# Two joins in a four-stage kernel: the preparation of the first attention, and the passage to the last layer

## The diff under test

It has two parts.

The preparation block of `xattn0` is gone, and its work stands in the attention's block. x's first tile is loaded first and its statistics are taken by VectorE (`bn_stats`), not by ScalarE's sums; the first tails are taken by VectorE, not GpSimd. The turn of Wo, the folding of Wv, the second tile's statistics and the gates stand in the steps of batch 0. The raw weights lie in memory that the batch loop fills later. The loads of x's later tiles and of the later layers' small weights are spread over the batches.

In the passage the loads of LoRA's factors and W are spread over the steps from LAST-6 to LAST-1, each group behind that step's move. The turn of LoRA's B stands in the middle of the last weighing. The last pair's division, variance, root and addition to x are done inside the last layer's block, where the W tiles go through four PSUM slots in turn, with the turn of tile j ahead of the products of tile j-2.

The diff, cut to its core:

```diff
+        def first_stats(dve):
+            st, six = ins[:, 0], env["stats"][:]
+            dve.wait_ge(x_loaded[0], 16)
+            for h in range(2):
+                dve.bn_stats(six[:, 6 * h:6 * h + 6], X[:, 0, 512 * h:512 * h + 512]).then_inc(first_sums, 1)
+            dve.wait_ge(first_sums, 2)
+            dve.bn_aggr(st[:, 1:3], six).then_inc(S["in_square"], 1)
+            dve.wait_ge(S["in_square"], 1)
+            dve.tensor_scalar(st[:, 1:2], st[:, 1:2], -1.0, None, ALU.mult).then_inc(S["in_mean"], 1)
...
-        with ExitStack() as w:
...
-            @block.scalar
-            def _(act):
-                act.wait_ge(turned, 1)
-                act.activation(wq[0][:], work_ps[0][:, 0], ACT.Copy).then_inc(head_done, 1)
-                act.wait_ge(turned, 2)
-                act.activation(paired_rows(wk[0][:]), block_rows(work_ps[0][:, 1]), ACT.Copy).then_inc(head_done, 1)
-                row_sums(act, 0, first_junk[:])
-                row_root(act, 0)
-                act.wait_ge(b_done, 1)
-                act.activation(by_parity(bvo[:]), b_rows, ACT.Copy).then_inc(head_done, 1)
-                row_sums(act, 1, first_junk[:])
-                row_root(act, 1)
-                norm_x(act, 0)
-                act.wait_ge(g_loaded, 32)
-                act.activation(tg[:, 4:8], tg[:, 0:4], ACT.Tanh).then_inc(gates_done, 1)
-                act.activation(env["warm"][:], ident[:, 0:1], ACT.Exp).then_inc(S["warmed"], 1)
...
+            load_x(0)
+            sp.dma_start(q_raw[:], env["L0_xattn_Wq"].rearrange("(j p) c -> p j c", p=P)).then_inc(q_loaded, 16)
+            sp.dma_start(cx[:], env["ctx_dram"][0]).then_inc(S["ctx_loaded"], 16)
+            sp.dma_start(k_raw[:], env["L0_xattn_Wk"].rearrange("(j p) c -> p j c", p=P)).then_inc(k_loaded, 16)
+            sp.dma_start(o_raw[:], env["L0_xattn_Wo"]).then_inc(o_loaded, 16)
+            sp.dma_start(v_raw[:], env["L0_xattn_Wv"].rearrange("(j p) c -> p j c", p=P)).then_inc(v_loaded, 16)
+            load_x(1)
+            sp.dma_start(tg[:, 0:2], env["g_xattn"].unsqueeze(0).broadcast_to([P, 2])).then_inc(g_loaded, 16)
+            sp.dma_start(tg[:, 2:4], env["g_ffn"].unsqueeze(0).broadcast_to([P, 2])).then_inc(g_loaded, 16)
+            sp.dma_start(bo_row[:], env["L0_xattn_bo"].unsqueeze(0).broadcast_to([P, P])).then_inc(bias_loaded, 16)
+            sp.dma_start(gate_g[:, 0:1], env["L0_xattn_g"].rearrange("a p b -> p (a b)")).then_inc(bias_loaded, 16)
+            load_x(2)
             for b in range(NB):
                 if b:
                     move_queries(b - 1, 1)
                 if b + 1 < NB:
                     load_ctx(b + 1)
                 move_queries(b, 0)
+                for later in (2 * b + 3, 2 * b + 4):
+                    if later < NB:
+                        load_x(later)
+                if b == 7:
+                    load_lora(sp, env, 0)
+                if b == 8:
+                    load_second_weights()
...
+            def fold_values():
+                pe.wait_ge(v_loaded, 16)
+                pe.wait_ge(o_copied, 1)
+                for h in range(HEADS):
+                    lo = DIM_HEAD * (h % 2)
+                    rows = slice(lo, lo + DIM_HEAD)
+                    mm = pe.matmul(acc_ps[:, h % 2, (h // 2) * P:(h // 2 + 1) * P], v_raw[rows, h // 2, :],
+                                   o_turn[rows, h // 2, :], start=True, stop=True)
+                mm.then_inc(b_done, 1)
+            pe.wait_ge(ident_ready, 1)
+            turn_weights(q_raw[:].rearrange("p j c -> p (j c)"), work_ps[0][:, 0], q_loaded)
             turn_ctx(0)
+            turn_weights(k_raw[:].rearrange("p j c -> p (j c)"), work_ps[0][:, 1], k_loaded)
...
+                    if b == 0 and i == 0:
+                        pe.wait_ge(tail_done, 1)
                     queries(b, i)
+                    if b == 0 and i == 0:
+                        pe.wait_ge(tail_done, 2)
                     if i == 0:
                         pe.wait_ge(S["c_tail"], b + 1)
                         wait(pe, S["m_diag"], 2 * b)
                     keys(b, i)
+                    if b == 0 and i == 0:
+                        turn_weights(o_raw[:], acc_ps[:, 0], o_loaded)
                     if i >= 1:
                         if i == 1:
                             pe.wait_ge(S["ct_copied"], b + 1)
@@ -431,6 +416,8 @@
                         else:
                             pe.wait_ge(S["kt_copied"], 4 * b + i - 1)
                         turn_keys(b, i - 1)
+                    if b == 0 and i == 1:
+                        fold_values()
...
+            act.wait_ge(S["eps_set"], 1)
+            act.activation(env["warm"][:], eps[:], ACT.Sqrt).then_inc(eps_root, 1)
+            head_weights(wq[0][:], work_ps[0][:, 0], 1)
+            row_root(act, 0)
+            norm_x(act, 0)
             heads(0)
+            head_weights(paired_rows(wk[0][:]), block_rows(work_ps[0][:, 1]), 2)
             for b in range(NB):
                 act.wait_ge(S["ctx_turned"], b + 1)
                 wait(act, S["g_mm"], b)
@@ -546,6 +545,17 @@
                         copy_keys(b, i - 1)
                     exp_keys(b, i)
                     exp_queries(b, i)
+                    if b == 0 and i == 0:
+                        row_sums(act, 1, junk)
+                        row_root(act, 1)
+                        act.wait_ge(g_loaded, 32)
+                        act.activation(tg[:, 4:8], tg[:, 0:4], ACT.Tanh).then_inc(gates_done, 1)
+                        act.wait_ge(eps_root, 1)
+                        act.activation(env["warm"][:], ident[:, 0:1], ACT.Exp).then_inc(S["warmed"], 1)
+                    if b == 0 and i == 1:
+                        act.wait_ge(b_done, 1)
+                        act.activation(by_parity(bvo[:]), b_rows, ACT.Copy).then_inc(b_copied, 1)
...
+            def tail_first(t, src, name):
+                dve.wait_ge(S[name + "_head"], 1)
+                dve.tensor_tensor(t[1][:], src, f32(t[0][:]), ALU.subtract).then_inc(S[name + "_tail"], 1)
+            first_stats(dve)
+            dve.wait_ge(head_done, 1)
+            dve.tensor_tensor(wq[1][:], work_ps[0][:, 0], f32(wq[0][:]), ALU.subtract).then_inc(tail_done, 1)
+            row_scale(dve, 0)
+            tail_first(xh, xn[:], "x")
+            tail_first(ch, cx[:], "c")
+            dve.wait_ge(head_done, 2)
+            dve.tensor_tensor(paired_rows(wk[1][:]), block_rows(work_ps[0][:, 1]), f32(paired_rows(wk[0][:])),
+                              ALU.subtract).then_inc(tail_done, 1)
...
+    if layer == 0:
+        return (acc, work[1], turn, acc, work[0], work[1], turn, acc)[j]
+    return (work[0], work[1], turn, acc)[j % 4]
...
+class LastPair:
+    def __init__(self, env, ms, std, rcp_all, spread):
+        self.env, self.S, self.acc = env, env["attention_sems"], env["acc_ps"]
+        self.NB, self.N = env["X"].shape[1:]
+        self.h = 4 * self.NB - 1
+        self.ms, self.std, self.rcp, self.spread = ms, std, rcp_all[:, self.h % 2], spread[self.h % 2]
+        self.std_last, self.ctx_last = env["last_rows"]
+        self.width = self.N // 4
+    def products(self, dve):
+        S, h, w = self.S, self.h, self.width
+        means, squares = self.acc[:, h % 2, 0:w], self.acc[:, h % 2, w:2 * w]
+        by_tile, by_row = (lambda ap: ap.rearrange("p (t n) -> p t n", t=2)), (lambda ap: ap.rearrange("p (n t) -> p t n", t=2))
+        dve.wait_ge(S["pv_mm"], h + 1)
+        dve.wait_ge(self.spread, 16 * (h // 2 + 1))
+        dve.tensor_tensor(by_tile(means), by_tile(means), by_row(self.rcp), ALU.mult).then_inc(S["mean_out"], 1)
+        dve.wait_ge(S["var"], h - 1)
+        dve.tensor_tensor(by_tile(self.ms[:, h % 2, 1]), by_tile(squares), by_row(self.rcp), ALU.mult).then_inc(
+            S["sq_out"], 1)
+        dve.wait_ge(S["mean_out"], h + 1)
+        x = self.env["X"][:, self.NB - 1, 3 * w:4 * w]
+        dve.scalar_tensor_tensor(x, means, self.env["tg"][:, 5:6], x, ALU.mult, ALU.add).then_inc(S["x_mean"], 1)
+    def square_mean(self, act):
+        S, h, w = self.S, self.h, self.width
+        act.wait_ge(S["x_mean"], h + 1)
+        act.wait_ge(S["var"], h - 1)
+        act.activation(self.ms[:, h % 2, 0], self.acc[:, h % 2, 0:w], ACT.Square).then_inc(S["mean2"], 1)
+    def variance(self, pool):
+        S, h, w = self.S, self.h, self.width
+        pool.wait_ge(S["mean2"], h + 1)
+        pool.wait_ge(S["sq_out"], h + 1)
+        pool.tensor_tensor(self.std[:, 3 * w:4 * w], self.ms[:, h % 2, 1], self.ms[:, h % 2, 0], ALU.subtract).then_inc(
+            S["var"], 1)
+    def deviation(self, act):
+        S = self.S
+        act.wait_ge(S["var"], 4 * self.NB)
+        act.activation(self.std_last, self.std[:], ACT.Relu).then_inc(S["floor"], 1)
+        act.wait_ge(S["floor"], self.NB)
+        act.activation(self.std_last, self.std_last, ACT.Sqrt).then_inc(S["root"], 1)
+    def complete(self, dve):
+        env, S, b = self.env, self.S, self.NB - 1
```

(191 more changed lines are left out.)

93 lines of the change are left out of this document (67 added, 26 removed).

## The program it belongs to

```python
def _L1_xattn_ref(q, k, c, s, Wq, bq, Wk, bk, Ws, bs_):
    qp = jnp.einsum('oc,bcn->bon', Wq, instance_norm(q)) + bq[None, :, None]
    kp = jnp.einsum('oc,bcm->bom', Wk, instance_norm(k)) + bk[None, :, None]
    sp = jnp.einsum('oc,bcm->bom', Ws, s) + bs_[None, :, None]
    attn = jax.nn.softmax(jnp.einsum('bcn,bcm->bnm', qp, kp), axis=-1)
    mean = jnp.einsum('bnm,bvm->bvn', attn, sp)
    mean_sq = jnp.einsum('bnm,bvm->bvn', attn, sp * sp)
    std = jnp.sqrt(jax.nn.relu(mean_sq - mean * mean))
    return instance_norm(c) * std + mean
...
x = x + jnp.tanh(g_xattn[0]) * _L0_xattn_ref(_layernorm(x, axis=-1), ctx_4096, ctx_4096, ...)
x = x + jnp.tanh(g_ffn[0]) * _L0_ffn_ref(_layernorm(x, axis=-1), L0_ffn_W, ...)
x = x + jnp.tanh(g_xattn[1]) * _L1_xattn_ref(_layernorm(x, axis=-1), ctx_4096, ctx_4096, ctx_4096, ...)
x = x + jnp.tanh(g_ffn[1]) * _L1_ffn_ref(_layernorm(x, axis=-1), L1_ffn_lora_A, L1_ffn_lora_B, L1_ffn_W, ...)
```

## Where the time went without the edit

| what | value |
|---|---|
| median of 3 runs (lowest, highest) | 1678.39 us (1676.07, 1679.3) |
| the profiled execution, its span | 1678.86 us, 1677.0 us |
| PE busy | 1599.7 us (95%) |
| DVE busy | 1269.4 us (76%) |
| ACT busy | 1024.1 us (61%) |
| POOL busy | 792.2 us (47%) |
| mean granted TensorE clock | 0.982 |

### Profiler output for the unedited kernel

How to read it: one execution, slowest core, us unless ns; L and a number is a source line. 1 busy time by engine, 2 the same in 40 slices (tenths; PEclk the granted TensorE clock), 3 DMA queues, 4 the chain that set the end, 5 groups by cost and what they waited for, 6 DMA issues and landing times. The chain is left out here.

```text
span 1677.0 us, 26835 instructions
## 1 busy us (share of the span) xinstructions
PE 1599.7 (95%) x10027; PEld 1426.1 (85%) x10027; DVE 1269.4 (76%) x1657; ACT 1024.1 (61%) x1620; POOL 792.2 (47%) x413
## 2 busy tenths in 40 slices
PE   5999999999999799999799999999999999689998
PEld 4889998999899677887599999999999999668887
DVE  3889998998998457776677887888877888466552
ACT  5787877788777324233667777777777777341110
POOL 2354445444444300000488878888888887500000
PEclk9999999999999899999799999999999999899999
DMA  8333233232323314331465666566666765604332
GB/s 309 89 81 84 64 88 100 65 78 77 98 64 78 125 34 141 95 85 54 97 134 151 146 139 139 146 149 149 141 142 147 160 146 129 211 13 113 97 90 75
DMA packets 146789, 189.71 MB, mean 113 GB/s; under 512 B 23408, under 2 KB 114672, under 8 KB 146672
## 3 DMA queue, kind: packets, MB, share of 16 engines
q1 hardware_dynamic: 146672, 188.17, 44.3%
HBM read 64.31 MB, written 8.45 MB: 43 GB/s over the span
## 5 line engine op out<-in xcount | busy, mean ns | idle before, releaser
L1305 POOL TENSOR_TENSOR x_pt_l<-x_pt_land,x_pt_h 128x1024 fp32r<-128x1024 f32 x128 | 305.6, 2411 | 111.6 <-ACT x_pt_h L1486 111.6
L1369 PE MATMUL acc<-x_pt_h,x_v_l 128*128 128x256 f32 x1024 | 290.9, 284 | 0.0
L1369 PE MATMUL acc<-x_pt_h,x_v_h 128*128 128x256 f32 x1024 | 290.5, 284 | 0.3 <-POOL x_pt_l L1305 0.3
L1369 PE MATMUL acc<-x_pt_l,x_v_h 128*128 128x256 f32 x1024 | 290.0, 283 | 0.0
L321 POOL TENSOR_TENSOR a_qs<-a_qs,a_qrec 128x1024 f32<-128x1024 f32 x64 | 121.9, 1905 | 284.6 <-DVE a_qrec L607 284.6
L1369 PEld LDWEIGHTS acc<-x_pt_h,x_v_h 128*128 128x128 f32 x1024 | 193.5, 189 | 3.0 <-POOL x_pt_l L1305 0.5
L1369 PEld LDWEIGHTS acc<-x_pt_l,x_v_h 128*128 128x128 f32 x1024 | 193.0, 189 | 2.6
L1369 PEld LDWEIGHTS acc<-x_pt_h,x_v_l 128*128 128x128 f32 x1024 | 193.3, 189 | 0.0
L1565 DVE TENSOR_REDUCE x_smax<-work 128x1 f32<-128x1024 f32 x128 | 155.0, 1222 | 38.7 <-PE work L41 34.2
L1486 ACT ACTIVATE x_pt_h<-x_pt_land 128x1024 fp32r<-128x1024 f32 x128 | 128.3, 1050 | 81.5 <-PE acc L1369 62.4
L1571 DVE STREAM_TRANSPOSE x_p<-x_p 128x1024 f32<-128x1024 f32 x128 | 154.7, 1232 | 6.4 <-ACT x_p L1479 1.2
(11 more groups left out here) (273 smaller groups left out, 4233.2 us busy)
## 6 DMA issues: line engine op xcount, KB each, us to landing
x_pt_land<-x_p SPq DMA_DIRECT2D x256, 256.0 KB, 5.0
a_qt<-a_qb SPq DMA_DIRECT2D x256, 128.0 KB, 2.7
f_lands<-f_blocks SPq DMA_DIRECT2D x112, 128.0 KB, 2.7
stage<-in_ctx SPq DMA_DIRECT2D x17, 512.0 KB, 3.8
X<-in_x SPq DMA_DIRECT2D x16, 512.0 KB, 11.3
w_rows<-in_L_ffn_W SPq DMA_DIRECT2D x16, 512.0 KB, 6.9
x_kn_f<-in_ctx SPq DMA_DIRECT2D x16, 512.0 KB, 6.1
x_rcp_all<-sums SPq DMA_DIRECT2D x64, 128.0 KB, 4.0
```

The source lines that it names most:

```text
L1305: pool.tensor_tensor(pt_l[h % 3][:, t], pt_land[h % 3][:, t], f32(pt_h[h % 2][:, t]), ALU.subtract).then_inc(S["pt_tail"], 1)
L1369: mm = pe.matmul(out, w[:, k, e, :], moving(x, k), start=k == 0 and e == 0 and n == 0, stop=k == NT - 1 and e == 1 and n == 2)
```

## On the chip

The kernel now needs 1.3% less time.

| | before | after |
|---|---|---|
| median (lowest, highest), 4 runs each | 1677.47 us (1676.07, 1679.3) | 1655.36 us (1654.27, 1659.48) |
| ratio, 95% interval | | 0.987 (0.9857 to 0.9883) |
| the profiled execution, its span | 1678.86, 1677.0 us | 1656.3, 1654.5 us |
| PE busy | 1599.7 us | 1595.4 us |

The kernel became 22.1 us faster by the medians, 1.3%, with the same number of TensorE matmuls (10027). The spans of the two profiled executions differ by 22.5 us.

The account below looks back on a forecast made before the run. The prediction took TensorE to bound the kernel except at two places, the start and the passage to the last layer. From 1678.4 us it took 8.5 for the start and 14 for the passage, giving 1656 us, range 1648 to 1667.

Parts of the forecast that it names:

- The first projection: Start: x landed at 5 us, normalised by 9, head 1.06, tail about 1.2, first projection at 11.5, 11.6 us earlier.
- What comes back in batch 0: Start: ScalarE gets some 7 us of extra work in batch 0 against 4.24 idle, so 3 us come back.
- The two short sums of the prediction: Start: 11.6 us earlier, 3 back, net 8.5. Passage: 14.7 earlier, 2.5 from the clock, some 3 lost, net 14.
- The passage up to the first product: Passage to the last layer: tails at 1446, B turned by 1451.5, first LoRA product at 1457.5, 14.7 us earlier.
- The passage behind the first product: Last layer: full clock gives back some 2.5 us; the last pair's work on ScalarE holds the fifth W tile some 3.
- The clock's term: Passage: the full clock gives back some 2.5 us of the 12 us stretch at a granted clock of 0.72.
- The sum: Whole kernel: 1678.4 less 8.5 for the start and 14 for the passage gives 1656 us.
- the two terms: Net gains of the two places: 8.5 us at the start, 14 us in the passage to the last layer.
- The strongest other side: W on the moves' queue holds TensorE, some 15 us, and crowded batch 0 eats the start's gain: 1684 us; slower 0.03.

## Review

### Why the prediction was right, and which terms were off

**The cause.** The kernel went from 1677.47 to 1655.36 us because TensorE, which bounds it, stands idle for less time at two places. At the start its first projection moved from 23.12 to 11.79 us, and 7.2 us of that were left at the end of the first attention. In the passage to the last layer (from the last score product of the second attention to the last layer's last head product) it stood 13.2 us for the scaled LoRA factor B and now stands 3.2, and the passage is 12.7 us shorter. Two things made most of the second. The larger is the order on the DMA queue: three 512 KB loads (the factors and a reload of the context) no longer lie ahead of the last move of the scores. With the loads spread, and nothing else, in the kernel before, the time was 1672.03 us and the passage 6.4 us shorter; with the loads put back together in the kernel after, it was 1662.83 us and the passage 7.3 us longer. The other is that B's turn (its transpose on TensorE) stands in the middle of the last weighing of the values, so that half of the weighing fills its wait: with the turn put back ahead of the weighing, the kernel took 1661.19 us and the passage 4.5 us more. About 1 us is left for the last pair's completion inside the last layer, which no run isolated. With the new start alone the kernel took 1667.18 us.

**The first projection.** The prediction put it at 11.5 us, from x landed at 5 and normalised by 9. The first statistics of x began at 4.55, the normalisation ended at 9.39 and the projection began at 11.79: this step came out, 0.3 us late. Against the kernel before, x landed 3.2 us earlier, the statistics up to the normalisation took 5.0 us less, the way to the heads 1.9 less, and heads and tails 1.2 less. No run separates these four.

**What comes back in batch 0.** Expected: 3 us, because ScalarE gets some 7 us of work against 4.24 idle. Measured: 11.33 us ahead at the first projection, 7.3 ahead at batch 0's context copy (54.1 to 46.8), so 4.0 came back. More than half of it went a way that was not foreseen. VectorE stands 2.10 us at a reciprocal of one column, for a root that ScalarE gives only behind sums and a table load, and VectorE's next maxima stand behind it in its program; the second step took 9.04 us, where it took 6.81 before. With this reciprocal one step later it took 7.06. The Trainium skill, "ScalarE activation tables: per-element evaluation and per-set limits", section "What a function is on this engine", puts one table load at 1283 ns; the load ahead of this root took 1.28 us, so it agrees. Net, the prediction said 8.5 us. The profile of the kernel after gave 7.2 at the end of the first attention, and three other profiles with the same code for the start gave 7.6, 9.1 and 9.2, so 8.5 lies within what one execution differs from the next. By the medians the new start alone was worth 10.7 us (1677.86 to 1667.18), of which its profile, the slowest of four executions, shows 6.7. The two short sums of the prediction were rounded down: 11.6 less 3 is 8.6, and 14.7 plus 2.5 less 3 is 14.2, not 14.

**The passage up to the first product.** Expected: scores' tails done at 1446, B turned by 1451.5, first LoRA product 14.7 us earlier, all by the time of the kernel before. With 9.8 us added, by which the last score product came earlier (1424.9 to 1415.1), the kernel after has the tails at 1445.8 and B turned at 1452.5, and the product at 1458.5 where 1457.5 was said: 13.7 us earlier. One wait in it was not foreseen: GpSimd came to the factor only behind a variance, which waited 1.97 us for VectorE, and VectorE 4.52 us for the reload of the context, now queued behind both factors. The cause that the prediction gave, the last move ahead of the large loads, is shown. The first heads of the last scores start 15.1 us after the last score product in the kernel after and 21.8 with the loads together; in the kernel before they start after 21.5 us, and 15.0 with the loads spread. The traces show two parts of the 6.4 us between the kernel before and the kernel after: the move is issued 2.0 us sooner after that product (9.2 to 7.2), and its slowest piece lands in 5.1 us, not 9.0. Before, 1.5 MB stood just ahead of it on the queue and W only behind it; as the runs moved the factors, the reload and W together, what each of them cost is not separated. The Trainium skill, "DMA: Bandwidth & Descriptors", section "Queues, rings and completion order", says that each DMA engine takes the descriptors of a ring in order; the landing times agree with it.

**The passage behind the first product.** Expected: 2.5 us back from the full clock, and 3 us lost while ScalarE takes the last pair's square, roots and deviation ahead of the first weight head. The wait is there and measured 2.58 us. The clock's term did not come out: the stretch from the first LoRA product to the last head product grew by 1.0 us (199.6 to 200.6), not 0.5, and the granted clock, 0.67 in the ten microseconds from 1470 before, is 0.83 from 1450 after, not 1.00. The term was also counted in part twice, as 7.2 of the 12 us that it was taken from lie ahead of the first product (1472.18), where the 14.7 us already hold them. So the passage gave 12.7 us, and the prediction's 14 was 1.3 too many.

**The sum.** 8.5 + 14 = 22.5 was forecast and 22.1 measured by the medians. The match is in part luck: the two terms gave 19.9 us in the profile, and 2.8 us came from the second attention, which the sum didn't have. These 2.8 us are not shown to be the change's. Over seven profiles that stretch, with the same code but for its last steps, takes 625.8 to 626.6 us in four and 623.8 to 624.4 in three, and both groups hold profiles with the old start and with the new one.

**The strongest other side.** The prediction named 1684 us, if the W tiles on the moves' queue held TensorE for their transfers. It did not happen: from 1360 to 1426 us, with four of the eight W tiles loaded, the kernel after has no wait of TensorE in the profile, and the moves land in 4.9 us in the median, as before.

### What to carry to other kernels

Where a stage ends, the last small transfer that everything waits for should be issued ahead of the next stage's large loads, and these loads should be cut into pieces that follow each step's moves as soon as their memory is free: here that was worth 6 to 7 us. Then look at what TensorE still stands for, and put that wait in the middle of work that is ready instead of ahead of it: 4.5 us here. When preparation is merged into a running loop, small operations of an engine that wait for another engine's table load belong behind the loop's own work on that engine: here one such reciprocal made a step 2.0 us longer.

### What the runs showed of the hardware that was not expected

The opening of the second attention has two outcomes. Its 20 us from 2 us ahead of the first score product, in the kernel before, the kernel after and the kernel with the start alone (window, length, PE, PEld, DVE, ACT, POOL, clock, DMA, GB/s):

```profile
796.30:816.30 20.00, 13.54 (x38) 10.34 (x39) 14.72 (x20) 11.89 (x19) 4.73 (x2) 0.70 0.36 96
```

```profile
789.30:809.30 20.00, 12.50 (x40) 9.23 (x40) 15.49 (x21) 13.11 (x20) 5.25 (x3) 0.83 0.42 103
```

```profile
789.80:809.80 20.00, 13.35 (x38) 10.14 (x39) 14.68 (x20) 12.11 (x19) 4.73 (x2) 0.68 0.38 98
```

In all seven profiles the granted clock of this stretch is either 0.68 to 0.70 (four) or 0.83 (three), and the attention is 1.4 to 2.8 us longer with the lower one: the same instructions get the full 2.4 GHz sooner in one execution than in another. The kernel before with the loads spread, whose code up to here is that of before, had 0.83; the kernel with the start alone, whose code up to here is that of after, had 0.68. The Trainium skill, "TensorE: Matmul & The Clock Gate", Part 1, section "What's actually happening", names two states of this clock, 1.2 GHz for an idle engine and 2.4 GHz for a busy one. The turns of B agree with it: they took 1.97 us behind a wait of 7.79 us, and 1.09 us with half of a weighing just ahead of them. The start shows the same play: batch 0's context copy stands at 46.8, 46.4, 44.8 and 44.9 us in the four profiles with the same code for it, and its first step takes 7.4, 7.3, 5.9 and 5.9 us. In it one and the same projection product takes 0.63 us in the first of them and 0.40 in the third. A difference of 2 us between two profiles is therefore not a finding until it repeats.
